# Layer norms with a full-size reciprocal root, and a mixture of experts whose start is reordered

## What was changed

Layer norm: one matmul with a centring matrix (identity minus the mean matrix, made once in the first norm) gives the centred tokens in PSUM; ScalarE squares them from there; one full 128x128 matmul gives the variance on all channels' partitions; ScalarE computes exp(-0.5 ln(var + eps)) at 128x392; VectorE multiplies. The turning and the spreading matmuls go, and so do the subtraction and the reciprocal. Each kind of step is run for all blocks before the next kind.

Mixture: the splits of the weights move to POOL in the preceding layer norm; the tokens are split block by block (high part on ScalarE, low part on VectorE instead of POOL); the search for the first maximum is one scan instead of seven dependent instructions; in block 0 four up items go ahead of the turning, and four Gelus ahead of the Tanh; the wait for the spread's buffer moves from before the up matmuls to before the spread itself; FIRST_PART goes from 25 to 11, which puts the later steps of the next block's search and shares at earlier items.

```diff
-        pm, pr = (ctx.enter_context(nc.psum_tensor(f"{name}_{w}", [P, P_BANKS, 512], F32)) for w in ("pm", "pr"))
-        pv = ctx.enter_context(nc.psum_tensor(f"{name}_pv", [P, 2, 512], F32))
+        sq, rec = (sb(w, [P, NB, TB]) for w in ("sq", "rec"))
+        table, table_set = sb("table", [P, 1]), sem("table_set")
...
         @block.tensor
         def _(pe):
-            def mean(j):
-                if j >= P_BANKS:
-                    pe.wait_ge(centred, j - P_BANKS + 1)
-                pe.matmul(pm[:, j % P_BANKS, 0:TB], core.chan_mean[:], src[:, tk.cols(j)],
-                          start=True, stop=True).then_inc(mean_ready, 1)
+            if first_norm:
+                pe.wait_ge(centre_made, 1)
+            def centre(j):
+                pe.matmul(pc[:, j, 0:TB], core.centre[:], src[:, tk.cols(j)], start=True, stop=True).then_inc(centred, 1)
             def variance(j):
                 pe.wait_ge(squared, j + 1)
-                if j >= 2:
-                    pe.wait_ge(std_done, j - 1)
-                for t in range(TILES):
-                    mm = pe.matmul(pv[0:QT, j % 2, HALVES * t:HALVES * (t + 1)], sq[:, j, QT * t:QT * t + QT],
-                                   core.chan_mean[:, ::C], start=True, stop=True)
-                mm.then_inc(var_ready, 1)
-            def spread(j):
-                pe.wait_ge(rec_done, j + 1)
-                if j >= P_BANKS:
-                    pe.wait_ge(scaled, j - P_BANKS + 1)
-                for t in range(TILES):
-                    for h in range(HALVES):
-                        mm = pe.matmul(pr[rows(h), j % P_BANKS, QT * t:QT * t + QT],
-                                       rec[:, j, HALVES * t + h:HALVES * t + h + 1].to_broadcast([QT, C]),
-                                       core.ident[0:QT, 0:QT], start=True, stop=True)
-                mm.then_inc(spread_done, 1)
-            in_steps(mean, variance, spread)
+                pe.matmul(pv[:, j, 0:TB], core.chan_mean[:], sq[:, j, :], start=True, stop=True).then_inc(var_ready, 1)
+            for j in range(NB):
+                centre(j)
+            for j in range(NB):
+                variance(j)
         @block.vector
         def _(dve):
-            def centre(j):
-                dve.wait_ge(mean_ready, j + 1)
-                dve.tensor_tensor(xc[:, j, :], src[:, tk.cols(j)], pm[:, j % P_BANKS, 0:TB], ALU.subtract).then_inc(centred, 1)
-            def invert(j):
-                dve.wait_ge(std_done, j + 1)
-                dve.reciprocal(rec[:, j, :], std[:, j, :]).then_inc(rec_done, 1)
+            if first_norm:
+                dve.tensor_tensor(core.centre[:], core.ident[:], core.chan_mean[:], ALU.subtract).then_inc(centre_made, 1)
             def scale(j):
-                dve.wait_ge(spread_done, j + 1)
+                dve.wait_ge(rec_done, j + 1)
+                dve.wait_ge(centred, j + 1)
                 if gain is None:
-                    dve.tensor_tensor(dst[:, tk.cols(j)], xc[:, j, :], pr[:, j % P_BANKS, 0:TB], ALU.mult).then_inc(scaled, 1)
+                    dve.tensor_tensor(dst[:, tk.cols(j)], rec[:, j, :], pc[:, j, 0:TB], ALU.mult).then_inc(scaled, 1)
                     return
-                dve.scalar_tensor_tensor(sq[:, j, :], xc[:, j, :], gain, pr[:, j % P_BANKS, 0:TB],
+                dve.scalar_tensor_tensor(sq[:, j, :], rec[:, j, :], gain, pc[:, j, 0:TB],
                                          ALU.mult, ALU.mult).then_inc(scaled, 1)
                 dve.wait_ge(scaled, j + 1)
                 to = dst[:, tk.cols(j)]
@@ -989,19 +957,27 @@
                     dve.scalar_tensor_tensor(to, sq[:, j, :], shift, to, ALU.add, ALU.add).then_inc(out_done, 1)
                 else:
                     dve.tensor_scalar(to, sq[:, j, :], shift, None, ALU.add).then_inc(out_done, 1)
-            in_steps(centre, invert, scale)
+            for j in range(NB):
+                scale(j)
             dve.wait_ge(scaled if gain is None else out_done, NB)
         @block.scalar
         def _(act):
             def square(j):
                 act.wait_ge(centred, j + 1)
-                act.activation(sq[:, j, :], xc[:, j, :], ACT.Square).then_inc(squared, 1)
-            def root(j):
+                act.activation(sq[:, j, :], pc[:, j, 0:TB], ACT.Square).then_inc(squared, 1)
+            act.activation(table[:], core.eps[:], ACT.Ln).then_inc(table_set, 1)
+            for j in range(NB):
+                square(j)
+            for j in range(NB):
                 act.wait_ge(var_ready, j + 1)
-                act.activation(std[:, j, :], pv[0:QT, j % 2, 0:PER], ACT.Sqrt, bias=core.eps[0:QT]).then_inc(std_done, 1)
-            in_steps(square, root, lambda j: None)
+                act.activation(rec[:, j, :], pv[:, j, 0:TB], ACT.Ln, bias=core.eps[:]).then_inc(log_done, 1)
+            for j in range(NB):
+                act.wait_ge(log_done, j + 1)
+                act.activation(rec[:, j, :], rec[:, j, :], ACT.Exp, scale=-0.5).then_inc(rec_done, 1)
         if taug is not None:
...
+                    pool.wait_ge(ones_set, 2 if taug.shape[1] > HALVES * tk.n else 1)
+                    ex.divide(pool)
                 if setup is not None:
...
+        self.split = self.held(f"{name}_split")
+        self.w1hi, self.w1lo = sb("w1hi", [P, G * P], F32R), sb("w1lo", [P, G * P], F32R)
+        self.sel = sb("sel", [WR, G, P], F32R)
+    def divide(self, pool):
+        pool.wait_ge(self.w1_here, 16 * HALVES)
+        pool.tensor_copy(self.w1hi[:], self.w1s[:]).then_inc(self.split, 1)
+        pool.wait_ge(self.split, 1)
+        pool.tensor_tensor(self.w1lo[:], self.w1s[:], self.w1hi[:].bitcast(F32), ALU.subtract).then_inc(self.split, 1)
+        pool.wait_ge(self.w_here, 16 * self.W_LOADS)
+        pool.tensor_copy(self.sel[:], self.sel_in[:]).then_inc(self.split, 1)
+        pool.wait_ge(self.split, 3)
     def clear(self, pool):
         pool.memset(self.b2s[:], 0.0).then_inc(self.cleared, 1)
...
-    FIRST_PART, LAST_PART = 25, 5
+    FIRST_PART, LAST_PART = 11, 5
...
-        w1hi, w1lo = sb("w1hi", [P, G * P], F32R), sb("w1lo", [P, G * P], F32R)
-        sel = sb("sel", [WR, G, P], F32R)
...
         Tst = sb("Tst", [P, B, N], F32R)
-        L, first, second, seen = (sb(w, [QT, TILES, E]) for w in ("L", "first", "second", "seen"))
+        L, seen = (sb(w, [QT, TILES, E]) for w in ("L", "seen"))
+        inner = sb("inner", [QT, TILES, E])
+        marks = [sb(w, [QT, 1 + TILES * E]) for w in ("first", "second")]
+        first, second = (x[:, 1:].rearrange("p (n e) -> p n e", n=TILES) for x in marks)
         m1, m2, d, half, share1, share2 = (sb(w, [QT, TILES]) for w in ("m1", "m2", "d", "half", "share1", "share2"))
...
-            for part, ready, at in ((hi[:].bitcast(F32), t_hi, 0), (lo[:].bitcast(F32), t_lo, C)):
-                sp.wait_ge(ready, 1)
-                for b in range(B):
-                    sp.dma_start(Tst[at:at + C, b, :].bitcast(F32), part[rows(b), :]).then_inc(t_stacked, 16)
+            for j in range(NB):
+                c = slice(TB * j, TB * (j + 1))
+                for part, ready, at in ((hi, t_hi, 0), (lo, t_lo, C)):
+                    sp.wait_ge(ready, j + 1)
+                    for b in range(B):
...
         def _(pool):
+            pool.memset(inner[:], 1.0).then_inc(cleared, 1)
+            pool.wait_ge(cleared, 1)
+            pool.memset(inner[:, :, 0:1], 0.0).then_inc(cleared, 1)
+            for n, x in enumerate(marks):
+                pool.wait_ge(cleared, 2 + n)
+                pool.memset(x[:, 0:1], 0.0).then_inc(cleared, 1)
+            pool.wait_ge(cleared, 4)
             pool.memset(LL[:], 0.0).then_inc(cleared, 1)
-            pool.wait_ge(cleared, 1)
-            pool.wait_ge(t_hi, 1)
-            pool.tensor_tensor(lo[:], T[:], hi[:].bitcast(F32), ALU.subtract).then_inc(t_lo, 1)
-            pool.wait_ge(t_lo, 1)
-            pool.wait_ge(w_hi, 1)
-            pool.tensor_tensor(w1lo[:], w1s[:], w1hi[:].bitcast(F32), ALU.subtract).then_inc(w_split, 1)
-            pool.wait_ge(w_split, 1)
+            pool.wait_ge(cleared, 5)
             for j in range(NB):
...
-            for b in range(B):
-                turn(0, b)
             pe.wait_ge(ex.w_here, 16 * ex.W_LOADS)
-            pe.wait_ge(t_stacked, 16 * 2 * B)
-            pe.wait_ge(w_split, 1)
-            pe.wait_ge(sel_done, 1)
+            pe.wait_ge(ex.split, 3)
             for j in range(NB):
+                pe.wait_ge(t_stacked[j], 16 * 2 * B)
                 def spreads(m):
...
                         pe.wait_ge(gelu_done, ITEMS * j + m - UP_BANKS + 1)
-                    if spreads(m) and m >= B:
...
                             pe.wait_ge(hidden_done, ITEMS * j)
+                    else:
+                        pe.wait_ge(hidden_done, ITEMS * j + (g - 1) * B + b + 1)
                     pe.matmul(pw[:, b, 0:TB], sel[:, g, :], wS[:, cols(j, b)],
...
                     mm.then_inc(down_ready, 1)
```

(103 more changed lines are left out.)

3 lines of the change are left out of this document (removed).

## What the kernel has to compute

```python
x = x + neighbourhood_attention(group_norm(x))
x = triplet_gates(x)
t = to_tokens(x)
t = t + attention_with_feed_forward(ln(t))   # two more layer norms inside, with gain and shift
t = t + mixture_2(ln(t))                     # 8 experts, hidden size 256
t = t + attention(ln(t))
t = t + mixture_3(ln(t))                     # 8 experts, hidden size 64

def ln(v):
    return (v - mean(v)) / sqrt(var(v) + eps)

def mixture(xf):
    top_w, top_i = top_k(xf @ Wg + bg, 2)
    top_w = softmax(top_w)
    w_dense = sum(one_hot(top_i, 8) * top_w[..., None], axis=1)
    for e in range(8):
        h = gelu(xf @ W1[e] + b1[e])
        out = out + w_dense[:, e:e+1] * (h @ W2[e] + b2[e])
```

## Baseline

| what | before |
|---|---|
| median of 3 executions | 2355.39 us (2348.91 to 2475.55) |
| profiled execution | 2347.05 us |
| span of its slowest core (core 5) | 2345.3 us |
| spans of all cores | 2330.3 to 2345.3 us |
| mean granted TensorE clock | 0.916 to 0.923 of full speed |
| busy: PE, DVE, ACT, POOL | 2104.9, 1603.2, 1361.6, 1139.8 us |
| one 128x392 Square on ScalarE in ln_b (L999) | 0.53 us |
| one ACT_TABLE_LOAD ahead of the first Gelu in m2 (L2143) and in m3 | 1.28 us |
| POOL's split of the weights in m2 (L2021), in m3 | 4.49 us, 1.26 us |
| first up matmul of m2, of m3 | at 1816.08 us, 2323.86 us |
| stage m3: its first instruction, first hidden product | at 2311.23 us, 2326.69 us |

### Its profile

One profiled execution on the slowest core, in us unless ns is written; L12 is line 12 of the kernel. 1 busy time (PEld: TensorE's weight loads), 2 busy tenths in 40 slices (PEclk: granted clock), 3 DMA queues, 4 the chain that ended last, 5 costly groups with the idle time before them and its releaser, 6 DMA issues. The chain is left out here.

```text
span 2345.3 us, 46022 instructions; the slowest of 8 cores (2330.3 to 2345.3 us)
## 1 busy us (share of the span) xinstructions
PE 2104.9 (90%) x15657; PEld 1298.9 (55%) x15657; DVE 1603.2 (68%) x3976; ACT 1361.6 (58%) x3015; POOL 1139.8 (49%) x1039
## 2 busy tenths in 40 slices
PE   6799999559999999999999999999785998999994
PEld 3677777245555555555555555555244554555542
DVE  4687888367778777787877778786134564777852
ACT  2688888313666666666666666666422453366662
POOL 3112111011999999889999999998602002000000
PEclk9899999657999999999999999999876898799995
DMA  5222222112112122121221212112103001122101
GB/s 175 44 46 45 50 51 35 28 41 50 41 48 59 31 56 55 34 62 27 59 51 42 68 34 62 27 46 68 54 7 71 1 1 23 17 32 30 26 23 25
DMA packets 99375, 102.19 MB, mean 44 GB/s; under 512 B 71549, under 2 KB 87582, under 8 KB 95910
## 3 DMA queue, kind: packets, MB, share of 16 engines
q1 hardware_dynamic: 99142, 99.25, 18.9%
HBM read 43.94 MB, written 26.20 MB: 30 GB/s over the span
## 5 line engine op out<-in xcount | busy, mean ns | idle before, releaser
L1739 DVE TENSOR_REDUCE a_part_max<-a_psM 128x1 f32<-128x448 f32 (+1 forms) x1600 | 984.1, 673 | 302.2 <-PE a_psM L1580 301.4
L1709 ACT ACTIVATE a_prob<-a_psS 128x448 f32<-128x448 f32 (+1 forms) x1800 | 822.4, 542 | 366.4 <-PE a_psS L1594 361.6
L1594 PE MATMUL a_psS<-a_QS,a_KS 97*128 97x448 f32 (+1 forms) x1800 | 675.1, 392 | 14.9 <-DMA a_QS<-a_neg 8.6
L1580 PE MATMUL a_psM<-a_KS,a_QS 96*128 96x448 f32 (+1 forms) x1792 | 662.6, 392 | 18.8 <-DVE a_part_max L1739 13.3
L1454 POOL TENSOR_TENSOR a_sums<-a_sums,a_prob 128x448 f32<-128x448 f32 x448 | 522.2, 1166 | 64.3
L1454 POOL TENSOR_TENSOR a_sums<-a_prob 128x448 f32<-128x448 f32 x448 | 510.0, 1157 | 38.2 <-ACT a_prob L1709 38.2
L1594 PEld LDWEIGHTS a_psS<-a_QS,a_KS 97*128 97x128 f32 x1800 | 338.9, 190 | 271.6 <-ACT a_prob L1709 143.4
L1580 PEld LDWEIGHTS a_psM<-a_KS,a_QS 96*128 96x128 f32 (+1 forms) x1792 | 336.1, 192 | 111.4 <-DVE a_part_max L1739 75.3
L1609 PE MATMUL a_psO<-a_prob,a_V 128*32 128x448 f32 (+1 forms) x3456 | 397.6, 542 | 0.0
L525 ACT ACTIVATE na_S<-na_S,na_low 112x280 f32<-112x280 f32 x448 | 224.1, 526 | 40.8 <-DVE na_low L557 38.8
L459 PE MATMUL na_psT<-ident,na_S 112*100 112x112 f32 (+1 forms) x1344 | 203.3, 264 | 17.3 <-ACT na_probT L513 12.2
(11 more groups left out here) (291 smaller groups left out, 1888.6 us busy)
## 6 DMA issues: line engine op xcount, KB each, us to landing
scratch_a_part<-a_O SPq DMA_DIRECT2D x56, 224.0 KB
a_sides<-scratch_a_part SPq DMA_DIRECT2D x32, 392.0 KB, 4.7
scratch_na_qk<-room SPq DMA_DIRECT2D x14, 448.0 KB, 2.6
na_QS<-scratch_na_qk SPq DMA_DIRECT2D x64, 98.0 KB
na_KS<-scratch_na_qk SPq DMA_DIRECT2D x64, 98.0 KB
a_KS<-a_k_hi SPq DMA_DIRECT2D x16, 392.0 KB, 5.2
a_QS<-a_q_hi SPq DMA_DIRECT2D x16, 392.0 KB, 6.4
scratch_a_den<-a_D SPq DMA_DIRECT2D x224, 1.8 KB
```

Of the source, the lines that this page charges most:

```text
L1580: mm = pe.matmul(psM[0:QC, bank + i, 0:KB], QS[u % qk.bufs][SPLIT_ROWS, QC * c:QC * (c + 1)], KS[u % qk.bufs][SPLIT_ROWS, KB * kb:KB * (kb ...
L1594: pe.matmul(psS[:, n % RING, 0:TB], KS[u % qk.bufs][r, P * c:P * (c + 1)], QS[u % qk.bufs][r, TB * s:TB * (s + 1)], start=True, stop=True) ...
L1709: act.activation(prob[:, n % PROBS, :], psS[:, n % RING, 0:TB], ACT.Exp, scale=scale).then_inc(exp_done, 1)
L1739: dve.tensor_reduce(part_max[0:QC, seg[0] % 2, at:at + len(pairs)], psM[0:QC, bank:bank + len(pairs), 0:KB], AX.X, ALU.max).then_inc(item_ ...
```

## Measured

The kernel now needs 1.4% less time.

The changed kernel takes 2315.20 us (median of 6 runs), the kernel before 2349.43 us in the same runs; the ratio is 0.9855, with a 95% interval of 0.9836 to 0.9874: 34 us less.

A forecast was written before the change was run, and what follows sets the result against it. TensorE was taken to bound a full layer norm, and norms and mixture starts to lie on the path. Savings of 12.5, 7.5, 3.5 and 5 us sum to 28.5: 2355.4 becomes about 2327 us, range 2312 to 2346.

The forecast's parts named there:

- The norms: All six layer norms: 3 us saved in each of three plain, 1 in each of two with gain, 1.5 in the last; 12.5 us.
- the first mixture's start: Start to first hidden product: 21.3 us becomes about 15, with four Gelus done; 7.5 us saved.
- the first mixture's loop: ScalarE idles 57.1 us behind up matmuls, which wait 8.8 us for hidden products; perhaps 5 us come back.
- the last mixture: Smaller mixture: 15.5 us become about 14.5, plus a looser loop; 3.5 us saved.
- Two plain norms: Second attention's norm and ln_b, of three plain norms forecast to save 3 us each.
- ln_b: Full norm bound by TensorE: 8 products in about 10.6 us, a 3 us tail, perhaps a 1.3 us table load; 3 us saved.
- ln_1, ln_2: Norm with gain: 1 us saved, its two VectorE passes per block now trailing the Exps.
- The third attention's norm: Plain norm ahead of the third attention, with TensorE as the bound: 3 us saved.
- ln_d: The last, small norm: 1.5 us saved.
- The way to a slower kernel: Tables reload per norm and POOL's weight split overruns: norms lose 10 us, loop gives nothing, about 2362 us; over 2% slower 0.02.

## Review

### Why the prediction came out as it did

The forecast was 2327 us in a range of 2312 to 2346, from a sum of 28.5 us. Measured were 2315.2 us, 34 us less than before. The time lies in the range and near the sum, but several terms were wrong and partly cancelled, so that the sum came this near is in part luck. The stages of the traces gained 30.2 us; the other 4 us are not located.

The main cause of the outcome, the largest single part of it, is one moved wait: about 12 of the 34 us. The norms gained about 10 us and the first mixture's start 7.4. Before, TensorE did not begin the up matmuls of an item until the hidden product two items earlier had freed the buffer of the spread weights, although the up matmuls don't write that buffer. With this one wait moved to the spread itself, and nothing else changed, the kernel before became 0.9949 times as long (12 us, by the interval 7 to 17); the traces show 8.9 us in the first mixture's loop (134.2 to 125.3 us) and 5.3 us in the last one's (13.8 to 8.6), and 3.5 us lost in two norms between them, which ran at a lower granted clock on some cores. Put back alone in the changed kernel, it cost about 12 us by the ratios of the times, and 10 us by the two loops in the traces. The chain was up, Gelu, hidden product, and up again. In the last mixture before the change, at half the clock (0.50 from 2331.0 to 2334.5 us), the timeline shows it:

```profile
2331.38 0.59 ACT L2143 ACTIVATE m_gelu<-m_pu,m3w_b1s 128x392 f32<-128x392 f32 x1 [0.64 <-PE m_pu L2072]
...
2332.89 0.67 PE L2072 MATMUL m_pu<-m_Tst,m_w1hi 128*128 128x392 f32 x1 [0.24 <-DVE m_hidden L2237]
...
2333.92 0.59 ACT L2143 ACTIVATE m_gelu<-m_pu,m3w_b1s 128x392 f32<-128x392 f32 x1 [0.64 <-PE m_pu L2072]
```

The same Gelu of a pair recurs every 2.54 us; with the wait moved, at the same half clock and with the old order of the first block, pairs recur every 1.96 us (2294.01 to 2295.97 us). Part of the last mixture's 5.3 us goes with the granted clock: with the wait alone moved, the loop took 9.5 to 9.7 us on the two cores at 0.72 and 0.74, and 8.2 to 8.9 on the six at 0.84 to 1.00; before, it took 12.7 us on the core at 0.73.

- The first mixture's loop, 5 us forecast, 8.5 us measured: the mechanism was right, the size was not. I took 5 of the 8.8 us that the up matmuls waited for hidden products. With the wait alone moved all of it came back: that wait went from 9.0 us (median of the cores) to nothing, and the loop became 8.9 us shorter. The last mixture's loop gained about 4 us.
- The first mixture's start, 7.5 us forecast: 7.4 us measured, and in part by luck. The working gave 21.3 less about 15, which is 6.3 us; the rest stood for four Gelus done early, and they brought nothing: with the old order of Gelus and Tanh the first hidden product came 0.8 us earlier. Nor did the shorter search bring much: put back, it cost 0.3 us in the start and 1.6 us in the loop. What counted is that POOL no longer works beside the search: in the kernel before, seven steps took 5.60 us beside POOL's 4.49 us pass and 1.43 us after it, and the comparison ahead of them 1.86 us instead of 0.23. With all three passes over the weights done by POOL at the mixture's start, 5.1 us came back, by the search and by up matmuls that waited for the split. The split of the tokens, block by block and off POOL, was not put back by itself.
- The last mixture, 3.5 us forecast (1 for the start, the rest for the loop): 4.5 us measured, 0.6 in the start and 4.0 in the loop. The moved wait brought more than forecast, and the new order of the first block took about 3 us back: with the old order the mixture took 21.6 us instead of 24.7, with a start of 13.0 us instead of 14.8.
- The norms, 12.5 us forecast: 9.8 us between the two traces, and about 9 us of time when the old norms were put back into the changed kernel (13.8 us by the stages of that run's trace, where two of the old norms ran at a lower clock on some cores). The sum was near; its split was wrong. Two plain norms brought 2.8 and 2.6 us where 3 were forecast, by errors that cancelled. In ln_b the eight products took 7.6 us and not the 10.6 of the forecast (eight at its own 1.4 us would be 11.2), at granted clocks of 0.56 in the first half and 1.00 in the second, and the tail with its table load 4.5 us and not 3. That is 5.6 us less to the last product (17.7 to 12.1 us), of which the copies behind it took 2.5 back: they now start only at the very end, with the first product at 10.1 us after the first matmul, where before they went out while the norm ran. The step that failed here is that the norm's last product ends the stage. ln_1, forecast at 1 us, brought 4.2, because it had run at half the clock before on most cores (19.2 us at 0.50, 14.1 at 0.86 on one core). ln_2, forecast at 1 us, brought nothing: its last VectorE pass ended about 12.9 us after its first matmul before (median of the cores) and after, with the eight passes of gain and shift now in one row behind the Exps. The third attention's norm, forecast at 3 us, brought nothing. The step that failed there is that TensorE ends a norm's stage: the last product came 10.7 us after the first matmul before the change and 10.0 us after it since, while POOL cleared the attention's key buffers until 14.1 us in both. POOL's rows in the changed kernel, with the long one last (the norm's first matmul is at 1932.72 us):

```profile
1932.69 2.71 POOL L988 MEMSET a_Taug<- 1x3136 f32 x1 [29.07 <-POOLq L95]
...
1937.95 8.89 POOL L1117 MEMSET a_KS<- 97x3136 f32 x6
```

- ln_d, forecast at 1.5 us, brought 0.2. One block has nothing to overlap, and the chain of full-size square, variance, Ln, table load, Exp and product is as long as the old one (the product ends 7.0 us after the first matmul, 7.1 before).
- The way to a slower kernel: the table loads did come, an Ln and an Exp load of 1.28 us in each norm (in ln_b the four Ln take 2.56 us, the load behind them 1.28 and the four Exps 1.79). They are part of its measured 18.7 us. POOL's split did not overrun: without it ln_b took 18.5 us.

Not settled: why the old norms behind the first mixture ran at a lower granted clock on some cores when the wait was moved (0.51 to 0.59 on four cores, where it had been 0.92 to 0.93 on all). Not settled either: why the first mixture's loop took 0.7 to 1.2 us less in the runs with the split or the order put back. In the changed kernel's trace one block ran 32.8 us at a granted clock of 0.95 and its neighbour 31.2 at 1.00, which would be enough, but it was not tried by itself.

### What to carry to other kernels

Put each wait directly ahead of the instruction that writes the buffer it guards. A wait ahead of other work in the same in-order queue closes a loop between engines: here one such wait cost 12 us, and a search of seven steps cut to one brought 2. Look for what slows a long instruction before making it shorter: these seven steps took 1.43 us without POOL beside them. Before a stage is made shorter, look at what ends it last on all engines, POOL and the queue's copies too; a norm whose results all come at the end hands part of its gain to the copies behind it. And work done ahead helps only if it doesn't hold back what the next step waits for, and if the next item of the same kind isn't stuck: count where both stand in the queue.

### What the runs showed of the hardware

- A norm of many small matmuls takes 14.1 us at a mean granted clock of 0.86 and 19.2 us at 0.50, on different cores of one execution. The new norm, with 17 matmul instructions instead of 104 in the window, takes 14.7 to 16.0 us at 0.71 to 0.73. In both mixtures' starts the mean granted clock was 0.50, which is the lower level, 1.2 GHz, on every core before the change and on all but two (0.62, last mixture) after it; over m3's loop it averaged 0.58 before, 0.58 with the wait put back, 0.71 after and 0.93 with the wait alone, on the slowest core of each. What made it rise earlier is not shown. Windows of m3's loop in the kernel before:

```profile
2326.70:2340.50 13.80, 11.74 (x37) 6.68 (x36) 4.70 (x9) 3.79 (x7) 0.32 (x1) 0.58 0.00 0
```

and with the wait alone moved:

```profile
2317.50:2325.70 8.20, 7.63 (x37) 4.13 (x35) 4.68 (x9) 3.54 (x7) 0.33 (x1) 0.93 0.00 0
```

- An Ln followed by an Exp cost a table load of 1.28 us in between. The Trainium skill, page "ScalarE: Activation LUTs", section "Table sets: the hidden batching unit", has one set that holds both, so that ln and then exp need one load; the traces here show two in each norm (ahead of the first Ln, and between Ln and Exp), and the measurement decides. In ln_b the one ahead of Ln is hidden behind the first matmuls.
- A VectorE instruction of 0.23 us took 4.42 us beside a POOL instruction of 4.49 us, both reading SBUF: about the full time, not a share of it. In the kernel before, seven such steps took 5.60 us beside POOL's pass and 1.43 us without it.
